# Order of work in TensorE's queue in a chunked state-space kernel: one output projection and the column sums of squares moved

**Trace summary.** The page is one execution under the profiler, slowest core; times in us unless marked ns, Lnnn a source line. Parts: engine busy times, 40 slices in busy tenths (PEclk is TensorE's granted clock), DMA queues, the critical chain, the costliest instruction groups (busy, mean ns, idle before and its releaser), DMA issues.

```text
span 885.4 us, 17052 instructions
## 1 busy us (share of the span) xinstructions
PE 741.4 (84%) x4998; PEld 514.1 (58%) x4999; DVE 672.0 (76%) x1291; ACT 594.7 (67%) x1126; POOL 448.7 (51%) x542
## 2 busy tenths in 40 slices
PE   5555465369898999999999999999999999999984
PEld 4444442157675666666666666665666666666663
DVE  2799977733336888988889798888988889798862
ACT  3478642445557768687776968768687776968741
POOL 5256777810003556455654646546455654645553
PEclk9999997698999999999999999999999999999997
DMA  6566563476765014315052240514314152250410
GB/s 198 193 231 238 185 240 135 136 222 201 223 210 162 13 50 109 89 58 134 30 125 61 87 122 24 134 53 104 91 55 134 35 122 62 84 129 19 111 36 24
DMA packets 76450, 103.29 MB, mean 117 GB/s; under 512 B 10135, under 2 KB 59615, under 8 KB 76349
## 3 DMA queue, kind: packets, MB, share of 16 engines
q1 hardware_dynamic: 68765, 83.74, 32.4%
q0 software_dynamic: 7072, 18.83, 6.7%
q10 hardware_dynamic: 576, 0.26, 0.1%
HBM read 65.45 MB, written 37.36 MB: 116 GB/s over the span
## 4 chain that ended last, share of the span: by engine, by line
PE 51%; ACT 20%; DVE 9%; issue 7%; POOL 6%; DMA 3%; SPq 2%; ACTq 0%; POOLq 0%; DVEq 0%
PE bank L1339 10%; PE bank L1211 9%; PE bank L1206 6%; PE bank L1360 6%; POOL sorted_scratch L431 5%; ACT Em L669 4%; ACT xc L617 3%; PE bank L1353 3%; PE bank L1278 3%; PE bankL L1267 2%; ACT L669 2%; ACT L617 2%; PE bank L1267 2%; DMA ffn_x<-sorted_scratch 2%; ACT xsT L673 2%
## 5 line engine op out<-in xcount | busy, mean ns | idle before, releaser
L939 DVE SCALAR_TENSOR_TENSOR xc<-bank,conv_w_scaled,xc 128x511 f32<-128x511 f32 (+2 forms) x288 | 213.8, 743 | 32.4 <-ACT xc L606 28.8
L522 POOL TENSOR_TENSOR y<-y,sz 128x512 f32<-128x512 f32 x48 | 61.2, 1274 | 173.3 <-DVE y L1078 173.3
L1206 PE MATMUL bank<-xT,w_in 128*128 128x512 f16 x576 | 142.9, 386 | 4.1 <-DVE xc L939 3.2
L1339 PE MATMUL bank<-w_out,y 128*128 128x256 f32 x512 | 123.8, 385 | 5.1 <-DVE BT L1001 4.5
L1339 PEld LDWEIGHTS bank<-w_out,y 128*128 128x128 f32 x512 | 98.0, 192 | 24.6 <-DVE BT L1001 5.3
L673 ACT ACTIVATE xsT<-bank 128x512 f32<-128x512 f32 x64 | 37.9, 593 | 110.0 <-PE bank L1278 109.9
L1206 PEld LDWEIGHTS bank<-xT,w_in 128*128 128x128 f16 x576 | 56.9, 99 | 68.3 <-issue 9.0
L1211 PE MATMUL bank<-xT,w_in 128*128 128x512 f16 x372 | 90.4, 379 | 2.7 <-DVE S L1098 1.1
L606 ACT ACTIVATE xc<-bank,conv_bias_all,conv_w_scaled 128x512 f32<-128x512 f32 x96 | 74.1, 774 | 26.8 <-PE bank L1206 26.6
L478 POOL TENSOR_TENSOR Xw<-xsT,w_all 128x512 f32<-128x512 f32 x48 | 50.1, 1044 | 81.6 <-ACT xsT L673 81.6
L996 DVE SCALAR_TENSOR_TENSOR Em<-Em,bank 128x1024 f32<-128x1024 f32 x64 | 77.6, 1212 | 9.4 <-ACT Em L669 9.4
(11 more groups left out here) (229 smaller groups left out, 1616.6 us busy)
## 6 DMA issues: line engine op xcount, KB each, us to landing
ea_by_channel<-ea_scratch SPq DMA_DIRECT2D x30, 512.0 KB, 7.4
ffn_x<-sorted_scratch SPq DMA_DIRECT2D x72, 128.0 KB, 2.2
gate_scratch<-ffn_gate SPq DMA_DIRECT2D x36, 256.0 KB, 2.5
xg<-in_L_attn_x SPq DMA_DIRECT2D x16, 512.0 KB, 3.8
xT_scratch<-xTs SPq DMA_DIRECT2D x16, 512.0 KB, 3.1
xT<-xT_scratch SPq DMA_DIRECT2D x16, 512.0 KB, 9.9
out<-ob SPq DMA_DIRECT2D x16, 512.0 KB, 10.6
xin<-in_L_attn_x SPq DMA_DIRECT2D x15, 512.0 KB, 3.4
```

Source lines behind the costliest of these rows:

```text
L939: nc.vector.scalar_tensor_tensor(xc[:, b, u, tap:], bank[u % 2][:, 0:SEQ - tap], cws[:, u, TAPS - 1 - tap:TAPS - tap], xc[:, b, u, tap:], ...
L1206: last = mm(bank[u % 2][:, :], wz[:, w, k, DI + u * P:DI + (u + 1) * P], xT[:, b, a, k, :], start=(i == 0), stop=(i == 3 * KT - 1))
L1339: last = mm(bank[3][:, 2 * P:], y[:, c, k, :], wo[:, k, :], start=(k == 0), stop=(k == ZT - 1))
```

**Old kernel.**

- measured time: 884.97 us (884.51 to 885.32)
- profiled execution, its own time: 887.09 us
- its span: 885.4 us
- granted TensorE clock, mean: 0.973
- PE / DVE / ACT / POOL busy: 84% / 76% / 67% / 51%
- chain that ended last: PE 51%, ACT 20%, DVE 9%, issue 7%, POOL 6%
- L1339 output projection, 128x256 matmul: x512, mean 385 ns
- L1206 x unit, 128x512 matmul: x576, mean 386 ns

**Computes.**

```python
zxbcdt = xn @ in_proj_w.T                       # z 512, x 512, B 128, C 128, dt 8
xBC = silu(causal_conv4(xBC) + conv_b)          # by channel
Y_diag = einsum('bcln,bcsn,bhcls,bcshp->bclhp', C, B, exp(segsum(dt*A)), X*dt)
Y_off  = einsum('bcln,bchpn,bhcl->bclhp', C, state_before_chunk, exp(cumsum(dt*A)))
y = (Y_diag + Y_off + D * xs) * silu(z)
y = y * rsqrt(mean(y**2, -1) + EPS) * rms_w
s = x + y @ out_proj_w.T
out = x + s * silu(expert(xn))
```

**Change tried.** In chunk 3 the output projection of chunk 2 is issued directly behind the diagonal product, ahead of the transposes of the next sequence's x; in chunks 0 to 2 it stays last. In all chunks that have a z unit, the column sum of squares is issued behind it and no longer ahead of it. No other engine's queue changes, and no operation is added or removed.

```diff
                     last.then_inc(yd_done, 1)
+                    if c == CPS - 1:
+                        pe.wait_ge(B_evac, n + 1)
+                        out_proj(n - 1, (c - 1) % CPS)
                     bb, cc, ss = (b, c + 1, s) if c < CPS - 1 else (1 - b, 0, s + 1)
...
                     if conv_now and c < CPS - 1:
                         x_in(s + 1, 1 - b, 2 * c + 1, False)
+                    if conv_now:
+                        if c < CPS - 1:
+                            pe.wait_ge(S_ready, 3 * s + c + 1)
+                        else:
+                            pe.wait_ge(yo_ready, 3 * s + c)
+                        z_in(s + 1, 1 - b, c, bank[5][:, :])
                     if not first_chunk(first, c):
                         if c == CPS - 2 and more:
                             pe.wait_ge(exp_done, n + 3)
                         elif c < CPS - 1 or more:
                             pe.wait_ge(exp_done, n + 2)
                         square_sums(n - 1, (c - 1) % CPS)
-                    if conv_now:
-                        if c < CPS - 1:
-                            pe.wait_ge(S_ready, 3 * s + c + 1)
-                        else:
-                            pe.wait_ge(yo_ready, 3 * s + c)
-                        z_in(s + 1, 1 - b, c, bank[5][:, :])
                     if conv_now and c < 2:
                         x_in(s + 1, 1 - b, 2 * c + 2, False)
                     if c == CPS - 1 and more2:
                         x_in(s + 2, b, 0, False)
-                    if not first_chunk(first, c):
-                        if c < CPS - 1 or more:
-                            pe.wait_ge(B_evac, n + 2)
+                    if c < CPS - 1 and not first_chunk(first, c):
+                        pe.wait_ge(B_evac, n + 2)
                         out_proj(n - 1, (c - 1) % CPS)
```

**Effect.** Run time went down by 0.54%.

The changed kernel takes 879.85 us (median of 16 runs, 878.6 to 885.07); runs of the kernel before beside them took 885.35 us (16 runs, 884.18 to 889.83). The ratio is 0.9946, with a 95% interval of 0.9934 to 0.9958: 0.42 to 0.66% faster. The profiled execution of the changed kernel took 879.97 us, with a span of 878.2 us and a mean granted clock of 0.972. That of the kernel before was itself 1.7 us above its median, so the two spans lie 7.2 us apart where the medians lie 5.5 us apart.

A forecast was written before the change was run, and what follows sets the result against it. Bound: nearly always busy TensorE, the chain of waits alternating between its queue and ScalarE. 0.2 + 0.3 + 0.2 - 0.12, about 0.5 us, less 0.1 for VectorE, times 15 sequences is 6 us: 879 us, range 873 to 885.5.

The forecast's parts named there:

- 0.1 off for VectorE: Some 0.1 us a sequence taken off the summed gain, because VectorE is full in chunk 1.
- The projection, forecast at 0.2 us a sequence: Chunk 3: projection fills 1.14 us of TensorE idle time; at most 0.70 us kept, less 0.5 for the later x unit.
- The reason for the cap on the projection's gain: From chunk 3 on: ScalarE waits only 0.70 us for transposes behind the next diagonal product, so at most 0.70 is kept.
- 1.2 us by which the next diagonal product was forecast to come earlier: After chunk 3: with the projection moved up, the next diagonal product comes about 1.2 us earlier; at most 0.70 kept.
- the projection's inputs are long ready when it moves up: Chunk 3: the projection can start where TensorE's idle time starts, at 531.6, with no wait for its inputs.
- The sums in chunk 0, forecast at +0.2 us: Chunk 0: sums waiting for the exponential move behind the z unit, which with ScalarE's SiLU of x starts 0.2 us earlier.
- The sums in chunk 1, forecast at -0.12 us: Chunk 1: the sums lay in the wait for the state, which ends last; behind the z unit they lose 0.12 us.
- The sums in chunk 2, forecast at +0.3 us: Chunk 2: sums span 0.38 us, 0.17 idle; behind the z unit they cost 0.12, and it starts 0.3 us earlier.
- The way to a slower kernel, 890 us: Chunk 3: later transposes delay ScalarE beyond its slack, 0.5 us a sequence plus two small losses, no gain; slower 0.10.

**Why the prediction was right, and which of its terms were off.**

The time was forecast at 879 us and measured at 879.85 us; faster was given 0.75, and it is faster by 0.42 to 0.66%. The main cause is the output projection: in chunk 3 it now fills TensorE's waits for ScalarE's SiLU of x, B and C. With this move alone the kernel took 877.6 us, ratio 0.9917, and the sequence fell from 37.89 to 37.45 us. The sums of squares, moved on top of it, gave part of that back: both together are at 37.63 us and 879.85 us. That the total came out near the forecast is in part luck. The projection gave 0.44 us a sequence where 0.2 was forecast, the sums on top of it took 0.18 us away where some 0.3 us of gain was forecast, and one sequence near the end gave 1.2 us where a steady one gives 0.26. The forecast's terms also don't add up as it says: the projection at 0.2 us and the sums at 0.2 in chunk 0, -0.12 in chunk 1 and 0.3 in chunk 2 are 0.58 us and not about 0.5, so that with 0.1 off for VectorE 15 sequences give 7.2 us and a time of 877.8 us; the rounding brought the forecast nearer to what was measured.

| sequence, from the trace | projection last in chunk 3 | projection behind the diagonal product |
|---|---|---|
| sums ahead of the z unit | 37.89 us | 37.45 us |
| sums behind it in chunks 2 and 3 | not run | 37.35 us |
| sums behind it in chunks 0 and 1 | not run | 37.72 us |
| sums behind it in all | 37.76 us | 37.63 us |

**The projection, forecast at 0.2 us a sequence: right in mechanism, too small, measured 0.44.** The forecast took 0.70 us, ScalarE's wait for TensorE behind the SiLU of z, as the bound and subtracted 0.5 us for the x unit that comes later. With the projection moved alone, the stretch from the diagonal product of chunk 3 to the SiLU of z grew by 0.30 us (7.42 to 7.72), not 0.5. The forecast had credited only the idle time that the trace shows: 0.29 us between the transposes and the B and C product. From start to start the two lay 0.94 us apart (532.49 to 533.43) and lie 0.44 us apart without the wait (529.85 to 530.29), so filling it saved 0.50. The transposes come 0.91 us later behind the diagonal product, and 0.11 us is saved between the B and C product and the SiLU of z: 0.91 - 0.50 - 0.11 = 0.30. From the SiLU to the z unit of chunk 0 the gain was 0.58 us (5.40 to 4.82), and a further 0.17 us came between that z unit and chunk 3, where ScalarE's earlier exponential lets VectorE's convolution and so the state of chunk 1 come earlier: 0.58 + 0.17 - 0.30 = 0.45.

**The reason for the cap on the projection's gain, that ScalarE's queue then ends last: right, and shown.** With ScalarE's SiLU of z cut from 1.47 to 0.21 us the changed kernel took 865.3 us, and the same cut in the kernel before left 885.4 beside 885.1 us. In the last-but-one sequence, whose chunk 3 has no x unit ahead of that SiLU, the sequence shrank by 1.23 us (36.72 to 35.49), and by 1.42 us with the projection moved alone: there the whole 1.2 us by which the next diagonal product was forecast to come earlier is kept. The Trainium skill, page "TensorE: Matmul & The Clock Gate", section "Architectural detail: the array is 16× 32×32, not 1× 128×128", says that ScalarE and VectorE work through their queues strictly in order. The trace agrees: TensorE had the transposed x ready at 535.97 (L1278, 535.31 + 0.66), and ScalarE copied it (L673) at 536.94, directly behind the SiLU of z, which was in front of it in the queue.

**That the projection's inputs are long ready when it moves up: not so, and wrong with both parts.** The projection writes into a bank half that VectorE's `over_rms` has to read first. With the projection moved alone it found this done, but only by 0.23 us (`over_rms` ends at 527.79, the projection starts at 528.02). In the changed kernel TensorE comes to it 0.35 us earlier, counted from VectorE's new state of chunk 2, and waits 0.22 us; most of what the z unit of chunk 2 had gained went there.

**The sums in chunk 0, forecast at +0.2 us: wrong.** With the sums moved alone, the z unit of chunk 0 came 0.43 us sooner, but that of chunk 1 waited 0.56 us for the state and started as before, so nothing was kept. The forecast had taken off some 0.1 us for VectorE, which is full in chunk 1; VectorE's state, which ends last there, took the whole gain. With the projection moved as well, the last wait ahead of the z unit of chunk 0 is the state copy: TensorE waits 1.50 us there, and the sums that had stood in that wait for nothing cost 0.13 us behind the z unit.

**The sums in chunk 1, forecast at -0.12 us: right.** Moving them in chunks 0 and 1, with the projection moved, cost 0.27 us together (37.45 to 37.72), 0.13 and 0.14 by the z units' distances. That is read from the trace. In time that kernel took 884.7 us, 7.1 us more than with the projection moved alone, and 13 sequences of 0.27 us are only 3.5 us of it; the rest stays open.

**The sums in chunk 2, forecast at +0.3 us: right without the projection's move, not with it.** With the sums moved alone, the z unit comes 0.56 us sooner behind the x unit ahead of it (1.86 to 1.30 us), of which 0.13 us had been lost in chunk 1, and the sums behind it take 0.14 back. The sequence keeps 0.13 us in all; with nothing from chunk 0 and -0.13 from chunk 1 that leaves about 0.3 us for chunks 2 and 3. Together with the projection, they give 0.10 us (37.45 to 37.35), since TensorE then waits for VectorE.

**The step that failed was to add the parts.** The forecast priced each on the timeline of the kernel before. The first part changed which wait ends last in chunk 0 and in chunk 3, and by that turned 0.13 us of gain from the sums (37.89 to 37.76) into 0.18 us of loss (37.45 to 37.63). The order that the runs favour has the projection behind the diagonal product and the sums behind the z unit in chunks 2 and 3 only: 876.1 us. Its advantage over the projection alone is 0.10 us a sequence in the trace; in time the two intervals overlap.

**The way to a slower kernel, 890 us, did not come about.** It needed ScalarE's later transposed x to delay the SiLU of z by 0.5 us a sequence with nothing gained behind it. The delay was 0.30 us, and the slack of 0.70 us behind it was there.

Outside the steady sequence, 1.6 us of the 7.2 us between the two profiled spans lie behind the last state copy, and this is the lower granted clock and not work that was moved. The first and the second 5 us of TensorE from the last state copy on, before and then after, show it; the number behind the brackets is the granted clock.

```profile
844.10:849.10 5.00, 2.52 (x10) 0.83 0.00 0
849.10:854.10 5.00, 5.00 (x36) 0.83 0.00 0
```

```profile
838.53:843.53 5.00, 2.35 (x12) 1.00 0.09 26
843.53:848.53 5.00, 4.51 (x38) 1.00 0.00 0
```

The same eight matmuls of the projection there, before and after the change, from the timelines:

```profile
847.25 3.68 PE L1339 MATMUL bank<-w_out,y 128*128 128x256 f32 x8 [1.07 <-DVE BT L1001]
```

```profile
841.56 1.99 PE L1339 MATMUL bank<-w_out,y 128*128 128x256 f32 x8 [1.07 <-DVE BT L1001]
```

The work and the wait ahead of it are the same, and 1.69 us are the lower clock level, 1.2 in place of 2.4 GHz, for part of the stretch. From the last state copy to the end the profiles with such a drop are 41.15 to 41.30 us long and those without one 39.57 to 39.72 us. These are the six kernels with the SiLU of z in full: the clock fell there in the profiles of three (before; projection alone; sums behind in chunks 0 and 1) and not in the other three. The three in which it fell have the sums ahead of the z unit in chunks 2 and 3, and the other three have them behind it; but with the short SiLU of z it fell in both kernels, to 0.80 in the changed one, which has them behind. One profile each doesn't tell whether the order of work decides that, and it stays open.

**What to carry to other kernels.**

Work that is put into a wait of the busiest engine gains until the next engine's queue ends last; look for that engine's in-order work behind the moved piece (here ScalarE's SiLU of z), and read off its slack first. Price a second reordering on the timeline that the first one leaves: small work in front of a wait is free, and behind it costs its length. Where a filled wait sits between pipelined matmuls, take the distance from start to start, since it was 0.50 us where the idle time shown was 0.29 us.

**What the runs showed that had not been expected.**

- The two halves of one change gave 0.44 and 0.13 us a sequence alone and 0.26 us together; one half made the other one harmful.
- A wait that the profile put down to "issue" ahead of VectorE's gating (0.83 us in the changed kernel) was a wait for ScalarE: with the SiLU of z cut to 0.21 us it was gone. The Trainium skill, page "Perfetto Trace Analysis", section "Optimization Strategy", advises to look up which semaphore ends a gap and which instruction updates it; here the semaphore that the gating waits for led to the SiLU, where the profile's label named no engine.
- The granted clock of TensorE fell to its lower level for a part of the last sequence in some profiles and not in others (0.83 against 1.00 over the same 5 us), and made eight matmuls 3.68 us long in place of 1.99 us.
- The start of the second state copy differs by up to 3.5 us between the profiles of the six kernels with the SiLU of z in full (312.29 to 315.82), while within each of them the steady sequences agree within 0.1 us.
